# Decayed attention with the scores computed twice, and turned scores from folded queries and keys

## The chip, the cores and the metric

The kernel runs on the 8 cores of one Trainium2 chip. Each core holds the 1024 tokens of one of the two batches and returns a quarter of them; the decayed attention of this case is done in full by every core. A core has TensorE (PE; PEld is its weight load), VectorE (DVE), ScalarE (ACT), GpSimd (POOL) and SyncE (SP, which issues most DMAs). The metric is the time in microseconds of the slowest core, from one execution of the whole program; lower is better.

## What is computed

Two transformer-like layers. The change touches only the first attention, whose scores are multiplied by a decay before the softmax:

```python
q = (x @ Wq.T + bq).reshape(B, T, H, hd)      # T = 1024, H = 16 heads, hd = 8
k = (x @ Wk.T + bk).reshape(B, T, H, hd)
v = (x @ Wv.T + bv).reshape(B, T, H, hd)
scores = jnp.einsum('bqhd,bkhd->bhqk', q, k) * scale
lag = jnp.abs(idx[:, None] - idx[None, :]).astype(jnp.float32)
decay = jnp.exp(-alpha * lag * DT)            # alpha = 0.01
scores = scores * decay
attn = jax.nn.softmax(scores, axis=-1)
out = jnp.einsum('bhqk,bkhd->bqhd', attn, v).reshape(B, T, D)
```

## The kernel before, in words

`head_projections` makes queries and keys in channel-major layout, splits each into three bf16 parts that sum to the fp32 value, and stores the parts to DRAM (`q_parts`, `k_parts`). `load_queries` and `load_keys` bring them back with repetition, so that one matmul over 64 rows (`STACK`, eight products of parts by 8 channels) gives an fp32-like score. Two heads share a tile of 128 rows; keys of the other head are zero (`kpad`).

`decayed_attention` walks through 128 units. A unit is one head (`u`, 4 in a group), one block of 128 queries (`i`, 8) and one group of heads (`g`, 4). For a unit:

- PE, `scores` (L749): two matmuls of 512 columns, queries stationary, into one of two score banks.
- DVE (L827): one instruction of 1024 elements multiplies the scores by a slice of `decay` and takes the row maximum, into `weighted`.
- POOL (L730): negates the maximum, 128x1.
- ACT (L862): exp of 1024 elements in place, with the negated maximum as bias.
- PE, `turn` (L762): eight 128x128 transposes, so that keys lie on the partitions; four go to a bank that DVE copies out (`copy_a`, L811, 512 elements), four to a bank that ACT copies out (`copy_b`, L844).
- PE, `values` (L781): four fp32 matmuls of 256 columns, one for each head and each in its own 32 columns of the array, for one block of keys and a pair of query blocks.

Each engine's order is written out by hand. PE does `turn(k)`, `scores(k + 3)`, then `values` of the pair before; DVE does unit k and then the copy of unit k-2; ACT does the exp of unit k and the copy of unit k-1. The units are tied by semaphores: `scored`, `weighted`, `negmax`, `exped`, `turnedA`, `turnedB`, `copiedA`, `copiedB`. After the last unit PE finishes `values` for the last pair, ACT saves it (L849), and the next stage begins. `nc.Block()` is a section that all engines leave together. SP loads the queries and keys of later groups a group ahead.

Of the kernel before, what the change touches and what calls it, by code (L numbers as in the profile page):

```python
# [15 lines left out]
P = 128  # L16
# [14 lines left out]
HG = 4  # L31
# [15 lines left out]
STACK = TERMS * HD  # L47

# [56 lines left out]
def build(nc, att_in, ffn_in, mix_in, exp_in, row_in, x_in, out):  # L105
# [4 lines left out]
    with ctx:  # L110
# [3 lines left out]
        def sem(name):  # L114
# [28 lines left out]
        m.q_parts = nc.dram_tensor("q_parts", [NPART, NH, HD, N], BF16).ap()  # L143
        m.k_parts = nc.dram_tensor("k_parts", [NH, NPART, HD, N], BF16).ap()
        m.att_in, m.ffn_in, m.mix_in, m.exp_in, m.row_in, m.x_in = att_in, ffn_in, mix_in, exp_in, row_in, x_in
        m.part_stored = [sem(f"part{a + 1}_stored") for a in range(NPART)]
        m.queries_loaded, m.first_keys_loaded, m.keys_loaded = (
            [sem(f"{name}_loaded{h}") for h in range(HG)] for name in ("queries", "first_keys", "keys"))
# [25 lines left out]
        with nc.sbuf_tensor("ffn_tile", [P, FFN_W], F32) as m.ffn, nc.sbuf_tensor("raw", [P, NG * QB, P], F32) as m.raw:  # L174
            with nc.sbuf_tensor("attention_arena", [P, 31744], F32) as m.arena:
# [44 lines left out]
class Modulation:  # L220
# [48 lines left out]
    def squares_on_vector(self, dve):  # L269
# [5 lines left out]
        nc.vector.tensor_scalar(m.small[:, 1:2], m.a("bq"), float(HD) ** -0.5, None, ALU.mult)  # L275
# [227 lines left out]
def attention_tiles(m):  # L503
# [11 lines left out]
    t.qpair = take(2 * 2 * T // 2).bitcast(BF16).rearrange("p (u h q) -> p u h q", u=2, h=2)  # L515
    t.weighted = take(4 * T).rearrange("p (u k) -> p u k", u=4)
    t.probsT = take(2 * HG * QB * 2 * P).rearrange("p (u h k i q) -> p u h k i q", u=2, h=HG, k=QB, i=2)
    t.vstat = take(2 * QB * HG * 32).rearrange("p (u k h c) -> p u k h c", u=2, k=QB, h=HG)

    m.heads_end = at  # L520
    t.kpad = take(2 * HG * T // 2).bitcast(BF16).rearrange("p (u h k) -> p u h k", u=2, h=HG)
    t.vaug = take(NBLK * NH * (HD + 1)).rearrange("p (k h c) -> p k h c", k=NBLK, h=NH)
    t.decay = take(2 * T - P)
    assert at <= ar.shape[1], at
    return t


def attention_constants(m, pool):


    nc, t, step = m.nc, attention_tiles(m), m.pool.on(pool)

    nc.gpsimd.iota(t.decay[:, 0:T - P], pattern=[[-1, T - P]], base=T - P, channel_multiplier=1,
                   allow_small_or_imprecise_dtypes=True)
    step(nc.gpsimd.iota(t.decay[:, T - P:2 * T - P], pattern=[[1, T]], base=0, channel_multiplier=-1,
                        allow_small_or_imprecise_dtypes=True))


def gating_constants(m, pool):
# [15 lines left out]
    nc.gpsimd.tensor_copy(m.ident16[:, :], m.ident[:, :])  # L555
# [3 lines left out]
def head_projections(m, hC, mod):  # L559
# [6 lines left out]
    s_rest, s_full = m.sem("rest_ready"), m.sem("qk_full")  # L566
    summed = (s_q, s_k)
    base = N
    full = [m.arena[:, base + i * N:base + (i + 1) * N] for i in range(2)]
    rest = [m.arena[:, base + (2 + i) * N:base + (3 + i) * N] for i in range(2)]  # L570
    all_parts = m.arena[:, base + 4 * N:base + 4 * N + 2 * NPART * N // 2].bitcast(BF16).rearrange(
        "p (i a t) -> p i a t", i=2, a=NPART)
    parts = [[all_parts[:, i, j, :] for j in range(NPART)] for i in range(2)]
    assert base + 4 * N + 2 * NPART * N // 2 <= m.heads_end
    sup = lambda tile, s: tile[:, s * SUP:(s + 1) * SUP]
    half = lambda tile, s: tile[:, (s % 2) * SUP:(s % 2 + 1) * SUP]
    with nc.Block() as block:
        @block.tensor
        def _(pe):
            for s in range(NSUP):  # L580
                nc.tensor.matmul(half(m.bank[0], s), m.a("wq"), sup(hC, s), start=True, stop=True).then_inc(s_q, 1)
                nc.tensor.matmul(half(m.bank[1], s), m.a("wk"), sup(hC, s), start=True, stop=True).then_inc(s_k, 1)
# [8 lines left out]
        @block.gpsimd  # L591
        def _(pool):
            nc.gpsimd.memset(t.kpad[:, :, :, :], 0.0)
            nc.gpsimd.memset(t.vstat[:, :, :, :, :], 0.0)
            nc.gpsimd.memset(t.vaug[:, :, :, HD:HD + 1], 1.0)

        @block.scalar
        def _(act):
            for s in range(NSUP):
                for i, (bias, scale) in enumerate(((m.small[:, 1:2], float(HD) ** -0.5), (m.a("bk"), 1.0))):  # L600
                    act.wait_ge(summed[i], s + 1)
                    nc.scalar.activation(sup(full[i], s), half(m.bank[i], s), ACT.Identity, bias=bias,
# [8 lines left out]
        def _(dve):  # L611
# [11 lines left out]

            for s in range(NSUP):
# [1684 lines left out]
```

## Time and profile before

| | us |
|---|---|
| median of 3 runs | 672.95 (672.12 to 673.33) |
| the profiled execution, its own time | 674.51 |
| its span (core 7, the slowest) | 672.7 |
| attention, first score matmul to last save | 46.5 to 310.2 |
| the other seven cores' spans | 666.9 to 670.2 |

A window row shows, for a stretch, each engine's busy time with its number of instructions, then the mean granted TensorE clock as a share of 2.4 GHz. A timeline row shows start, duration, engine, line, operation, output and input, and in brackets how long the engine had been idle and what ended that. `x4` means several instructions merged in one row; an fp32 matmul is recorded as two passes, so four of them read `x8`.

### The profile page before, as it was taken

How to read it: one execution, taken by the hardware profiler on the slowest of the kernel's cores; microseconds unless marked ns; L12 is line 12 of the kernel's file. 1: busy time of each engine (PE TensorE's matmuls, PEld its weight loads, DVE VectorE, ACT ScalarE, POOL GpSimd, SP SyncE). 2: the span in 40 equal slices, each digit the busy share in tenths (PEclk: the TensorE clock that was granted, in tenths of full speed). 3: DMA queues.
4: the chain of work that ended last, by engine and by line, in shares of the span. 5: the costliest groups of instructions: out<-in, count | busy, mean ns of one | idle time of the engine just before them, and what ended most of it. 6: DMA issues, size and time to landing. Idle time of an engine off the chain costs nothing. (4 is left out here: it accounts for less than half of the span.)

```text
span 672.7 us, 9323 instructions; the slowest of 8 cores (666.9 to 672.7 us)
## 1 busy us (share of the span) xinstructions
PE 545.5 (81%) x3270; PEld 310.8 (46%) x3270; DVE 488.7 (73%) x966; ACT 411.4 (61%) x607; POOL 152.4 (23%) x219
## 2 busy tenths in 40 slices
PE   2719999999999999997449987996996527776798
PEld 2406565665655656565315654623543111111476
DVE  3738999999999999983645548455666989997432
ACT  3428888888888888884532323405845767775542
POOL 1520101101110110116001117000230147886100
PEclk9958999999999999999658996996995855555599
DMA  8341001000100000000000000000007000000000
GB/s 249 105 113 60 5 2 33 31 1 2 44 21 1 1 2 1 1 2 1 1 0 0 1 0 0 2 0 0 0 1 251 36 0 1 0 0 0 0 1 8
DMA packets 4856, 16.50 MB, mean 25 GB/s; under 512 B 1298, under 2 KB 1426, under 8 KB 4426
## 3 DMA queue, kind: packets, MB, share of 16 engines
q1 hardware_dynamic: 4090, 15.52, 7.1%
q0 software_dynamic: 720, 0.40, 0.3%
q8 instruction: 26, 0.43, 0.3%
q14 instruction: 20, 0.16, 0.1%
HBM read 14.20 MB, written 1.70 MB: 24 GB/s over the span
## 5 line engine op out<-in xcount | busy, mean ns | idle before, releaser
L827 DVE CUSTOM_DVE_ANT_0 attention_arena<-bank,attention_arena 128x1024 f32<-128x1024 f32 x128 | 156.2, 1221 | 26.8 <-PE bank L749 25.0
L862 ACT ACTIVATE attention_arena<-attention_arena,small 128x1024 f32<-128x1024 f32 x128 | 146.5, 1145 | 11.6 <-POOL small L730 10.7
L762 PE MATMUL bank<-ident,attention_arena 128*128 128x128 f32 x1024 | 142.5, 282 | 0.9 <-ACT attention_arena L862 0.9
L762 PEld LDWEIGHTS bank<-ident,attention_arena 128*128 128x128 f32 x1024 | 112.3, 142 | 53.1 <-issue 37.2
L844 ACT ACTIVATE attention_arena<-bank 128x512 f32<-128x512 f32 x128 | 76.3, 596 | 44.1 <-PE bank L762 44.1
L749 PE MATMUL bank<-attention_arena 128*128 128x512 bf16 x256 | 77.9, 387 | 18.3 <-DMA attention_arena<-q_parts 18.3
L811 DVE COPY attention_arena<-bank 128x512 f32<-128x512 f32 x128 | 87.9, 687 | 6.1 <-PE bank L762 6.1
L730 POOL TENSOR_SCALAR small<-small 128x1 f32<-128x1 f32 x128 | 26.6, 208 | 231.5 <-DVE small L827 231.5
L781 PE MATMUL bank<-attention_arena 128*32 128x256 f32 x1024 | 77.2, 389 | 0.6 <-ACT raw L849 0.6
L781 PEld LDWEIGHTS bank<-attention_arena 128*32 128x32 f32 x1024 | 22.8, 108 | 48.2 <-issue 44.8
L2032 POOL TENSOR_TENSOR mixer_arena<-mixer_arena 128x1024 f32<-128x1024 f32 x16 | 37.5, 2346 | 21.1 <-ACT mixer_arena L1975 21.1
L1986 ACT ACTIVATE bank<-mixer_arena 128x1024 f32<-128x1024 f32 x32 | 35.7, 1115 | 8.3 <-DVE mixer_arena L2016 8.3
L1948 PE MATMUL bank<-mixer_arena,ident 128*128 128x512 f32 x32 | 33.2, 1139 | 8.1 <-POOL mixer_arena L2041 8.0
L1939 PE MATMUL bank<-mixer_arena,sel_n 96*128 96x512 bf16 x32 | 16.5, 620 | 24.7 <-DVE mixer_arena L1998 13.6
L749 PEld LDWEIGHTS bank<-attention_arena 128*128 128x128 bf16 x256 | 25.1, 99 | 21.6 <-issue 20.1
L2010 DVE CUSTOM_DVE_ANT_0 mixer_arena<-bank,mixer_arena 128x768 f32<-128x768 f32 x32 | 29.4, 955 | 2.5 <-POOL mixer_arena L2032 0.2
L1566 POOL TENSOR_TENSOR scaled_low<-ffn_tile,scaled_high 128x512 fp32r<-128x512 f32 x8 | 10.3, 1290 | 75.4 <-ACT scaled_high L1627 75.4
L1350 ACT ACTIVATE scaled_n_high<-ffn_tile 128x512 fp32r<-128x512 f32 x16 | 10.1, 632 | 28.2 <-DVE ffn_tile L1322 28.1
L1322 DVE TENSOR_TENSOR ffn_tile<-ffn_n,bank 128x512 f32<-128x512 f32 x16 | 10.9, 688 | 19.3 <-PE bank L1241 19.3
L2209 ACT ACTIVATE ex_tmp<-bank,late 128x256 f32<-128x256 f32 x36 | 15.1, 470 | 14.5 <-PE bank L2165 14.3
L2244 DVE TENSOR_TENSOR ex_tmp<-ex_tmp,bank 128x512 f32<-128x512 f32 x16 | 10.3, 684 | 18.7 <-PE bank L2177 18.2
L1975 ACT ACTIVATE mixer_arena<-bank 128x1024 f32<-128x1024 f32 x16 | 16.4, 1024 | 10.9 <-PE bank L1939 10.8
(345 smaller groups left out, 898.2 us busy)
## 6 DMA issues: line engine op xcount, KB each, us to landing
late<-exp_w SPq DMA_DIRECT2D x1, 4694.5 KB, 16.7
ffn_tile<-ffn_w SPq DMA_DIRECT2D x1, 3072.0 KB, 18.8
attention_arena<-q_parts SPq DMA_DIRECT2D x32, 48.0 KB
attention_arena<-k_parts SPq DMA_DIRECT2D x13, 96.0 KB
att_tile<-att_w SPq DMA_DIRECT2D x1, 1037.0 KB, 8.5
q_parts<-attention_arena SPq DMA_DIRECT2D x3, 256.0 KB, 2.6
k_parts<-attention_arena SPq DMA_DIRECT2D x3, 256.0 KB, 3.5
xC<-x_channels SPq DMA_DIRECT2D x1, 512.0 KB, 6.6
```

The lines of the kernel that those rows point to most:

```text
L730: nc.gpsimd.tensor_scalar(negm[:, slot:slot + 1], rowmax[:, slot:slot + 1], -1.0, None, ALU.mult).then_inc(z.negmax, 1)
L749: mm = nc.tensor.matmul(score[u % 2][:, h * SUP:(h + 1) * SUP], t.qpair[:, g % 2, u // 2, i * P:(i + 1) * P], t.kpad[:, g % 2, u, h * SUP: ...
L762: mm = nc.tensor.transpose(bank[:, j * P:(j + 1) * P], t.weighted[:, u, (k0 + j) * P:(k0 + j + 1) * P], m.ident[:, :])
L781: mm = nc.tensor.matmul(pv[32 * h:32 * (h + 1), :], t.vstat[:, g % 2, kb, h, :], t.probsT[:, pair % 2, h, kb, :, :].rearrange("p i q -> p ...
L811: nc.vector.tensor_copy(t.probsT[:, pair % 2, u, 0:KB, i % 2, :], turnA[k % 2].rearrange("p (k q) -> p k q", q=P)).then_inc(z.copiedA, 1)
L827: nc.vector.tensor_tensor_reduce(t.weighted[:, u, :], score[u % 2][:, :], t.decay[:, start:start + T], 1.0, NEG, ALU.mult, ALU.max, rowmax ...
L844: nc.scalar.activation(t.probsT[:, pair % 2, u, KB:QB, i % 2, :], turnB.rearrange("p (k q) -> p k q", q=P), ACT.Copy).then_inc(z.copiedB, 1)
L862: nc.scalar.activation(t.weighted[:, u, :], t.weighted[:, u, :], ACT.Exp, bias=negm[:, slot:slot + 1]).then_inc(z.exped, 1)
L1948: nc.tensor.matmul(y, m.ident[:, :], t.g_read[:, n % 2, :, :].rearrange("p h t -> p (h t)"), start=False, stop=n == DS - 1, skip_group_che ...
L1986: nc.scalar.activation(dA[h][:, :], t.span[:, h, :], ACT.Exp, scale=t.A[:, h * DS + n:h * DS + n + 1]).then_inc(z.decayed, 1)
L2010: nc.vector.tensor_tensor_reduce(g, dA[h][:, 0:LEAD], g, 1.0, 0.0, ALU.mult, ALU.add, t.carry[:, at:at + 1]).then_inc(z.folded, 1)
L2032: nc.gpsimd.tensor_tensor(t.g[:, n % GB, 1, :], t.Bs[:, n % BB, :], t.u[:, 1, :], ALU.mult).then_inc(z.pool_driven, 1)
```

## The change

- A unit still gets `scores` and the DVE instruction with the row maximum, but its exp, its copies and its eight transposes are gone. The two score matmuls now use 64 rows each: key half 0 on rows 0 to 63, key half 1 on rows 64 to 127.
- Only the diagonal blocks of a pair of query blocks (256 of the 1024 key columns) use what DVE wrote. POOL subtracts the row maximum from them (`lower`, L897, 128x256), PE transposes them (`turn`, L996), ACT takes their exp.
- All other blocks are computed a second time, already turned (`across`, L1034): keys stationary, queries moving, 51 rows, bf16. The decay exp(-alpha (q - k)) is a factor of the query times a factor of the key. These factors are made once on POOL and ACT, multiplied in on DVE, split into parts and stored to DRAM (`qk_folded`), and loaded by `load_folded`. Three rows of the queries hold minus the row maximum in three bf16 parts, against rows of ones in the keys.
- The row maxima of 8 units become those three rows by `lines` on POOL (9 small instructions), four matmuls (`turn_lines`, L1006) and two ACT copies (`put_lines`, L1121). `spread` (L947, POOL) copies them for the second side in half of the chunks.
- Key blocks far from the query chunk need one more factor of two to a power: `scale` (L935, POOL, 128x256 bf16), for 18 of the 24 off-diagonal blocks of a group of heads, 72 in all.
- ACT (`exps`, L1111) takes the exp of 512 elements twice for each of 128 blocks b, straight from PSUM into `probsT`.
- `values` has the same number of matmuls. The 128 units stay; 8 units are one chunk (`CHUNK`) with 8 blocks. PE handles block b ten steps after unit b (`LAG`), and `values` two after that.

The core of the diff:

```diff
+            def lower(k):
+                pool.wait_ge(z.weighted, k + 1)
+                nc.gpsimd.tensor_scalar(own(k), own(k), t.rowmax[:, k % 32:k % 32 + 1], None, ALU.subtract).then_inc(z.lowered, 1)
...
+            def scale(b):
...
+                nc.gpsimd.tensor_scalar(t.scaled[:, n % SCALED], t.kf[:, g % 2, :, side, at:at + P],
+                                        t.power[:, side, c % 4, j:j + 1], None, ALU.mult).then_inc(z.keys_scaled, 1)
...
+            for k in range(UNITS + LAG):
...
+                if k < UNITS:
+                    lower(k)
+                    if k % CHUNK == CHUNK - 1:
+                        lines(k // CHUNK)
+                if 0 <= k - LAG + 2 < UNITS:
+                    scale(k - LAG + 2)
+                if k - LAG >= 0 and (k - LAG) % QB == 3:
+                    spread((k - LAG) // QB, k)
...
-                slot = k % 8
-                pool.wait_ge(z.weighted, k + 1)
-                after(pool, z.exped, k - 7)
-                nc.gpsimd.tensor_scalar(negm[:, slot:slot + 1], rowmax[:, slot:slot + 1], -1.0, None,
-                                        ALU.mult).then_inc(z.negmax, 1)
...
                 for h in range(2):
-                    mm = nc.tensor.matmul(score[u % 2][:, h * SUP:(h + 1) * SUP],
-                                          t.qpair[:, g % 2, u // 2, i * P:(i + 1) * P],
-                                          t.kpad[:, g % 2, u, h * SUP:(h + 1) * SUP], start=True, stop=True)
+                    rows = slice(KT * h, KT * (h + 1))
+                    mm = nc.tensor.matmul(score[k % 2][:, h * SUP:(h + 1) * SUP],
+                                          t.q[g % 2][rows, e, u % 2, i * P:(i + 1) * P],
+                                          t.k[g % 2][rows, e, u % 2, :], start=True, stop=True)
...
+            def across(b, s, c):
...
+                for q in range(2):
+                    for e in range(2):
+                        rows = slice(KT * e, KT * e + FOLDED)
+                        mm = nc.tensor.matmul(tiles[tile_of(b, e) % 3][:, q * 2 * P:(q + 1) * 2 * P], keys[rows, q, :],
+                                              t.qf[rows, g % 2, q, side, at:at + 2 * P], start=True, stop=True)
...
+            for k in range(UNITS + LAG + BEHIND):
+                if 0 <= k - LAG < UNITS:
+                    weights(k - LAG)
+                if k + AHEAD < UNITS:
+                    scores(k + AHEAD)
+                if 0 <= k - LAG - BEHIND:
+                    values(k - LAG - BEHIND)
...
+            def exps(b):
+                c, s = divmod(b, QB)
+                for e in range(2):
+                    after(act, z.pv_done, b + 1 - PROBS)
+                    act.wait_ge(z.filled, tile_of(b, e) + 1)
+                    nc.scalar.activation(t.probsT[:, b % PROBS, e].rearrange("p q t -> p (q t)"),
+                                         tiles[tile_of(b, e) % 3], ACT.Exp).then_inc(z.emptied, 1)
```

Ahead of the units there is more work too: `attention_constants` (POOL) makes the exponents, `fold_factors` (POOL, beside the head projections) adds a memset of 3072 elements, a tensor-scalar of 3072 and four tensor-tensors of 768; the zeroing of `kpad` goes. At the start of the attention block ACT takes four exps of 768, DVE four products of 768, and the two folded tensors are split into three parts (two copies of 1536 on ACT, twice; two subtractions on DVE; two on POOL), before POOL comes to its first `lower`.

POOL in the attention block, from the queue of its keys on. Before, nearly all of it is the negation of a maximum:

```order
L665 DMA attention_arena<-k_parts 16x1024
L730 TENSOR_SCALAR small<-small 128x1
L724 COPY attention_arena<-attention_arena 128x32x9
L730 TENSOR_SCALAR small<-small 128x1 x32
L724 COPY attention_arena<-attention_arena 128x32x9
```

And POOL now, from the third parts on (L893) over the end of the first chunk to its scaled keys: L897 is `lower`, L903 to L917 are `lines`, L935 is `scale`.

```order
L893 TENSOR_TENSOR attention_arena<-attention_arena 128x1536 x2
L897 TENSOR_SCALAR attention_arena<-attention_arena 128x256
L956 COPY attention_arena<-attention_arena 128x32x9
L897 TENSOR_SCALAR attention_arena<-attention_arena 128x256 x7
L903 TENSOR_SCALAR attention_arena<-attention_arena 128x8
L908 CAST attention_arena<-attention_arena 128x4 x2
L911 TENSOR_TENSOR attention_arena<-attention_arena 128x4 x2
L914 CAST attention_arena<-attention_arena 128x4 x2
L917 TENSOR_TENSOR attention_arena<-attention_arena 128x4 x2
L897 TENSOR_SCALAR attention_arena<-attention_arena 128x256 x4
L935 TENSOR_SCALAR attention_arena<-attention_arena 128x256
L897 TENSOR_SCALAR attention_arena<-attention_arena 128x256
```

For each unit POOL's 128x1 instruction became one of 128x256, and in most steps a second one of that size stands behind it.

PE in the steady part of the attention block; bank0 and bank1 hold scores, bank2 and the first half of bank3 the turned blocks, the second half of bank3 the output. Before:

```order
L762 MATMUL bank2<-ident,attention_arena 128x128 x8
L749 MATMUL bank1<-attention_arena 128x512 x2
L781 MATMUL bank3<-attention_arena 32x256 x4
L762 MATMUL bank3<-ident,attention_arena 128x128 x4
L762 MATMUL bank2<-ident,attention_arena 128x128 x4
L749 MATMUL bank0<-attention_arena 128x512 x2
```

And now, the last block of the first chunk, the two diagonal blocks and the first other block of the second:

```order
L1034 MATMUL bank2<-attention_arena 128x256 x4
L983 MATMUL bank1<-attention_arena 128x512 x2
L1059 MATMUL bank3<-attention_arena 32x256 x4
L996 MATMUL bank3<-ident,attention_arena 128x128 x4
L996 MATMUL bank2<-ident,attention_arena 128x128 x4
L1006 MATMUL bank2<-ident16,attention_arena 128x128 x4
L983 MATMUL bank0<-attention_arena 128x512 x2
L1059 MATMUL bank3<-attention_arena 32x256 x4
L996 MATMUL bank3<-ident,attention_arena 128x128 x4
L996 MATMUL bank2<-ident,attention_arena 128x128 x4
L983 MATMUL bank1<-attention_arena 128x512 x2
L1059 MATMUL bank3<-attention_arena 32x256 x4
```

In six steps of eight the eight transposes became four bf16 matmuls of 256 columns; in two they stay, and in one of these the four line matmuls come on top.

## Rows read from the trace of the kernel before

**Rows 1.** The profile's page, section 1: busy time, share, instructions.

```profile
PE 545.5 (81%) x3270; PEld 310.8 (46%) x3270; DVE 488.7 (73%) x966; ACT 411.4 (61%) x607; POOL 152.4 (23%) x219
```

**Rows 2.** Windows: start to end, length, busy (xcount) per engine, PEclk, DMA, GB/s.

```profile
56.00:300.00 244.00, 243.08 (x2160) 146.02 (x2158) 223.55 (x370) 203.09 (x262) 26.73 (x126) 1.00 0.04 13
```

**Rows 3.** Timeline of one step in the steady part.

```profile
150.98 0.59 PE L749 MATMUL bank<-attention_arena 128*128 128x512 bf16 x2
...
151.51 0.64 PE L781 MATMUL bank<-attention_arena 128*32 128x256 f32 x8
...
152.08 1.09 PE L762 MATMUL bank<-ident,attention_arena 128*128 128x128 f32 x8
...
153.01 0.59 PE L749 MATMUL bank<-attention_arena 128*128 128x512 bf16 x2
```

**Rows 4.** The page, section 5: busy, mean ns of one, idle before.

```profile
L827 DVE CUSTOM_DVE_ANT_0 attention_arena<-bank,attention_arena 128x1024 f32<-128x1024 f32 x128 | 156.2, 1221 | 26.8 <-PE bank L749 25.0
```

**Rows 5.** Groups of POOL's instructions by shape.

```profile
L2032 POOL TENSOR_TENSOR mixer_arena<-mixer_arena 128x1024 f32<-128x1024 f32 x16 | 37.5, 2346 | 21.1 <-ACT mixer_arena L1975 21.1
L730 POOL TENSOR_SCALAR small<-small 128x1 f32<-128x1 f32 x128 | 26.6, 208 | 231.5 <-DVE small L827 231.5
L2041 POOL TENSOR_TENSOR mixer_arena<-mixer_arena 128x512 f32<-128x512 f32 x16 | 20.3, 1268 | 2.0 <-issue 2.0
L2232 POOL TENSOR_SCALAR ex_tmp<-ex_tmp 128x512 f32<-128x512 f32 x2 | 3.0, 1520 | 9.1 <-ACT ex_tmp L2209 9.0
L594 POOL MEMSET attention_arena<- 128x2048 f32 x1 | 2.1, 2087 | 0.0
L724 POOL COPY attention_arena<-attention_arena 128x288 f32<-128x288 f32 x4 | 1.8, 449 | 0.0
```

**Rows 6.** Timelines of POOL's pair L2232, and of POOL beside DVE in the mixer.

```profile
532.94 0.60 POOL L1910 CAST mixer_arena<-mixer_arena 32x512 bf16<-32x512 f32 x1 [25.34 <-DVE mixer_arena L1875]
...
536.55 1.20 DVE L1881 SCALAR_TENSOR_TENSOR mixer_arena<-mixer_arena 128x1024 f32<-128x1024 f32 x1
536.69 1.53 POOL L1910 CAST mixer_arena<-mixer_arena 32x512 bf16<-32x512 f32 x1 [1.92 <-DVE mixer_arena L1875]
...
558.88 1.27 POOL L2041 TENSOR_TENSOR mixer_arena<-mixer_arena 128x512 f32<-128x512 f32 x1
558.90 0.96 DVE L2010 CUSTOM_DVE_ANT_0 mixer_arena<-bank,mixer_arena 128x768 f32<-128x768 f32 x1
...
635.75 3.12 POOL L2232 TENSOR_SCALAR ex_tmp<-ex_tmp 128x512 f32<-128x512 f32 x2 [8.99 <-ACT ex_tmp L2209]
```

**Rows 7.** Timeline of ACT reading two 128x512 tiles from PSUM in a row.

```profile
378.71 0.60 ACT L1339 ACTIVATE ffn_tile<-bank 128x512 f32<-128x512 f32 x1 [0.85 <-PE bank L102]
...
379.20 0.59 ACT L1341 ACTIVATE ffn_qkv<-bank 128x512 f32<-128x512 f32 x1
```

**Rows 8.** Timeline from the head projections to the first unit.

```profile
18.93 6.92 POOL L593 MEMSET attention_arena<- 128x8192 bf16 x1 [12.99 <-POOLq L477]
...
34.88 1.28 ACT L853 ACT_TABLE_LOAD   x1 [1.71 <-PEq L577]
...
36.52 1.89 ACT L856 ACTIVATE attention_arena<-attention_arena,small 128x1920 f32<-128x1920 f32 x1
...
46.49 2.00 PE L749 MATMUL bank<-attention_arena 128*128 128x512 bf16 x4 [16.25 <-DMA attention_arena<-q_parts]
```

**Rows 9.** Timeline of PE's transposes in the first unit.

```profile
51.36 1.92 PE L762 MATMUL bank<-ident,attention_arena 128*128 128x128 f32 x8
```

**Rows 10.** Windows, columns as in rows 2: the first units, and the mixer stage.

```profile
46.00:56.00 10.00, 7.45 (x26) 4.55 (x27) 6.05 (x10) 4.03 (x5) 1.26 (x5) 0.51 0.23 73
...
560.00:580.00 20.00, 15.46 (x23) 3.78 (x23) 19.43 (x33) 15.88 (x18) 15.85 (x10) 0.50 0.00 0
```

**Rows 11.** Timeline of the stage's last save.

```profile
309.84 0.38 ACT L849 ACTIVATE raw<-bank 128x256 f32<-128x256 f32 x1 [3.86 <-PE bank L781]
```

More of the change, by code:

```diff
@@ L720, in _ @@
-            for k, (g, i, u) in enumerate(units):
-                if i == 0 and u == 1:
-                    after(pool, z.pv_done, QB // 2 * (g - 1))
+            for e in range(2):
+                load_keys(m, pool, t, 0, e, m.first_keys_loaded)
+            pool.wait_ge(z.constants, POWERS)
+            step(nc.gpsimd.tensor_copy(t.power.rearrange("p s c j -> p (s c j)"), t.far16))
+            for e in range(2):
+                step(nc.gpsimd.memset(t.power[KT * e:KT * e + LINE, :, :, :], 1.0))
@@ new lines, in turn_lines @@
+            def turn_lines(c):
+                pe.wait_ge(z.lines_ready, c + 1)
+                after(pe, z.emptied, lines_tile(c) - 2)
+                tile = tiles[lines_tile(c) % 3]
+                for q in range(2):
+                    for i in range(2):
+                        mm = nc.tensor.matmul(tile[:, (2 * q + i) * P:(2 * q + i + 1) * P], t.lines[:, c % 2, q, i, :],
+                                              m.ident16[:, :], start=True, stop=True)
+                mm.then_inc(z.filled, 1)
@@ new lines, in put_lines @@
+            def put_lines(c):
+                act.wait_ge(z.filled, lines_tile(c) + 1)
+                side = 1 if c % 4 == 0 else 0
+                at = (c % 4 - 1 + side) * 2 * P
+                for e in range(2):
+                    rows = slice(KT * e, KT * e + LINE)
+                    ins = nc.scalar.activation(t.qf[rows, (c // 4) % 2, :, side, at:at + 2 * P],
+                                               tiles[lines_tile(c) % 3][rows, :].rearrange("p (q t) -> p q t", q=2), ACT.Copy)
+                ins.then_inc(z.emptied, 1)
@@ L869, in _ @@
-            copy_b(len(units) - 1)
-            save(PAIRS - 2)
-            save(PAIRS - 1)
+            nc.scalar.activation(m.rowg[:, 0:2 * E], m.row[:, at:at + 2 * E], ACT.Exp, scale=-1.0).then_inc(z.constants, 1)
+            for x in range(2):
+                act.wait_ge(z.folded, 2 + x + 1)
+                nc.scalar.activation(t.parts[:, x, 1], t.prod[:, x], ACT.Copy).then_inc(z.half2, 1)
+            act.wait_ge(m.folded_stored, FOLDED_STORED)
+            for b in range(UNITS):
+                exps(b)
+                if b % QB == 0:
+                    put_lines(b // QB)
+                if b % QB == 1 and b > QB:
+                    save(b // QB - 1)
```

490 lines of the change are left out of this document (341 added, 149 removed).

## The prediction, made before the changed kernel ran

> **What bounds the kernel now.** The page says TensorE is the busiest engine, 81% of the span [rows 1]. That is an average over stages, so I read the attention stage by itself. Between 56 and 300 us PE is busy 243.1 of 244 us at full clock, DVE 223.6, ACT 203.1, POOL 26.7 [rows 2]: the stage is PE's. The timeline gives its step: scores start at 150.98, `values` at 151.51, transposes at 152.08, the next scores at 153.01 [rows 3]. So a step is 0.52 scores, 0.57 values, 0.93 transposes, together 2.02 us, and 128 of them are 259 of the 263.7 us from the first score matmul at 46.49 [rows 8] to the end of the last save at 310.22 [rows 11]. Nothing outside the stage depends on the change except through when it ends: I take all later stages at their length of before.
>
> **PE after the change.** Scores are two matmuls of 512 columns on separate halves of the rows. If the two halves run side by side, the 0.43 us of columns in the slot of 0.52 become 0.21, a slot of 0.30. `across` has as many columns (4 x 256), so again 0.30, or 0.52 if serial. A step with `across` is then 0.30 + 0.30 + 0.57 = 1.17, serial 1.61. The two diagonal steps of a chunk keep 0.93 of transposes: 1.80 and, with 0.21 for the line matmuls, 2.01; serial 2.02 and 2.23. Means over eight steps: (6 x 1.17 + 1.80 + 2.01) / 8 = 1.35 us, serial 1.74. No row has two row halves at once, but column groups do overlap: `values` runs eight passes of 256 columns in a slot of 0.57, while eight transposes of 128 columns take 0.93 [rows 3]. I take 1.35.
>
> **ACT and DVE after.** ACT loses the exp of 1024 and the copy, and gets two exps of 512 from PSUM; two such reads start 0.49 us apart [rows 7]. With two line copies and a save per chunk: 0.98 + (0.98 + 0.38) / 8 = 1.15 us. DVE keeps L827, 1.22 us [rows 4], and loses its copy: 1.22.
>
> **POOL after.** This engine now works on tiles. Per unit it has a `lower` of 128x256, and 72 times a `scale` of the same size. The trace has the form tensor-scalar at two sizes: 0.208 us for one element and 1.520 for 512 [rows 5]; the line through both gives 0.86 for 256. Neighbours overlap by 0.04 (L2032 into L2041), or have a gap of 0.08 (the pair of L2232 takes 3.12 [rows 6]), so 0.82 to 0.94 from start to start; I take 0.88. Bounds further out: the COPY row has 0.449 for 288 elements [rows 5], which makes some 0.41 for 256; upward, POOL beside a DVE instruction with two SBUF inputs went from 0.60 to 1.53 [rows 6], a factor of 2.5. I set that aside in the middle of the stage, since DVE's only work there is L827, and the same kind of instruction (L2010) left POOL's L2041 at its usual 1.27 [rows 5, 6].
>
> Smaller items: `lines` is nine small instructions of some 0.2 with four waits of its own, 2.3 us by estimate from L730; sixteen of them 36.8. `spread`, two copies of 512 elements of 0.60 [rows 6] and their waits, 1.7; eight, 13.6. L956, 4 x 0.45. Up to the last `lines`, 128 `lower` and 66 `scale` are issued: 194 x 0.88 = 170.7. The sum is 170.7 + 36.8 + 13.6 + 1.8 = 222.9 us, 1.74 per unit. That is above PE's 1.35, DVE's 1.22 and ACT's 1.15: **POOL becomes the bound.** Behind a late `lower` wait the transposes, behind these in PE's queue the scores, and behind them DVE; but scores of unit k+2 need only what POOL did in step k-2, so POOL itself finds its input ready. A seventh of the stage is bought back, not a third.
>
> **The way to the first unit.** Before, the head projections began at 18.9 and the attention block at about 34.9 [rows 8]. POOL's part of that section now has memsets of 3072 and 2048 (5.2 us, by 2.09 for 2048), a tensor-scalar of 3072 (7.9, by the same line as above), four tensor-tensors of 768 (1.8 each between the 1.27 and 2.35 of rows 5; 7.2) and small ones (1.3): 21.6, and some more for DVE's two-input instructions beside it. The section is left together, so the block starts at about 41.5 instead of 34.9, 6.6 us later. In the block, ACT loads its table (1.28), takes four exps of 768 (3.6) and copies the first parts (two of 1.7), the decay's exp follows (1.9) and then the second parts (3.4); with the wait for DVE's products between them, DVE can start units at about 54, and POOL, after the second parts and two subtractions of 1536 at 3.4 each, its first `lower` at about 62. A wait for the folded tensors' round trip through DRAM near the third scaled block adds about 1.7. Before, the first unit's DVE work began near 48. Queries and keys (12 and 8 DMA issues) land inside this stretch: no cost.
>
> **The sum.** 62.2 + 1.7 + 222.9 = 286.8 for the last `lines`. Then eight blocks remain for PE and ACT: turned lines 0.5, the second diagonal step 1.4, six steps of some 1.3, two last `values` 1.2 and the save 0.8: 11.7. The stage ends at 298.5 instead of 310.2, a gain of 11.7 us. From the profiled execution's 674.5 that leaves 662.8; its run was 1.5 above the median of 672.95, so I predict 661.
>
> **Rivals.**
>
> POOL's tile instructions are cheap (B). If a one-input instruction costs what COPY does, 0.41, POOL needs 194 x 0.41 + 52 = 132 us, 1.03 per unit, and PE is the bound with 1.35, some 1.4 with the exchange of three PSUM tiles between PE and ACT. The section ahead shortens by 4: first `lower` at 58, first chunk through at 64, then 128 x 1.4 and 2: 245, or 65 us sooner, 608. For it: memset and copy run near 1.0 to 1.2 ns per element [rows 5]. Against it: both L2232 rows have 1.52 for 512, and are of the very form. The Trainium skill, page GPSIMD Engine Reference, section 4.1, says that one-input work on GpSimd is about line-rate; that would be this rival, and the L2232 row speaks against it. Between the two, at 0.65 per instruction, some 635.
>
> POOL's instructions are dear (C, slower). The forecast's gain is gone when a tile instruction costs 0.88 + 11.7 / 194 = 0.94 us, the top of what the L2232 pair allows. A pointer scalar, bf16 operands, and up to three semaphore waits on each `scale` are in no row. At 1.05 the time is 33 higher: 694.
>
> PE falls to 1.2 GHz (D, slower). Now PE waits for POOL in each step. In the mixer, PE is busy 15.5 of 20 us and the granted clock is 0.50 throughout; in the first units it is 0.51 [rows 10]. At that clock eight transposes took 1.92 instead of 1.09 [rows 9, 3], and a mean step would be (6 x 0.43 + 2 x 1.71 + 0.43) / 8 + 0.43 + 1.1 = 2.33. With a third to a half of the stage there, 128 x 0.59 / 2 = 38: some 695. Against it: at 2.33 PE would be without a pause, and a PE without a pause is what rose to 1.00 in rows 2.
>
> Row halves don't run side by side (E). PE at 1.74 meets POOL at 1.74, and their waits add: some 1.85 per unit, 14 more, 675. The Trainium skill, TensorE: Matmul & The Clock Gate, part 3, states that matmuls in different row groups run at the same time; by that E falls away and the sum stays.
>
> **Chances.** The forecast (POOL near 0.88) 0.50, of it 0.44 faster, 0.03 the same, 0.03 slower. B 0.16, between A and B 0.08, both faster. C 0.10 and D 0.10, slower. E 0.06, 0.02 the same and 0.04 slower. About 0.2% is what a measurement of this kernel can tell from no change. Faster 0.68, same 0.05, slower 0.27. The range takes in B below and the times of C and D above, 602 to 697; the forecast's own range, by 0.82 to 0.94, is 649 to 673.
>
> **What would show it.** L897 and L935 near 0.86 us, POOL busy over 90% between 70 and 285 us with hardly an idle time that ends on DVE, DVE and ACT near 70%. PE's idle times end on POOL (`lowered`, `keys_scaled`, `lines_ready`). The pair L983 takes a slot near 0.3, clock near 1.0. The attention block begins near 41, the first L897 near 62. I am wrong if L897 is near 0.4, if POOL waits for DVE in each unit, if PEclk is 0.5 in the middle of the stage, or if the first `lower` starts after 70.

## The result, and the profile after

The changed kernel takes 693.54 us (median, 692.57 to 694.34) beside 673.14 us for the kernel before on the same chip: a ratio of 1.0305, with a 95% interval of 1.0287 to 1.0323. It is slower by 20.4 us, where 661 was predicted. The profiled execution has a span of 692.5 us on core 6; the other cores lie between 684.3 and 691.0. Some executions of a kernel fall into a slower state, in which the cores of one die show a lower clock; medians and ratios here leave them out.

The page's section 1 of the changed kernel, to be read beside [rows 1]:

```profile
PE 485.9 (70%) x2952; PEld 241.2 (35%) x2952; DVE 425.4 (61%) x845; ACT 371.0 (54%) x648; POOL 371.5 (54%) x491
```

PE lost 60 us of work, DVE 63, ACT 40; POOL gained 219. The windows of the steady part answer to [rows 2] (columns as there):

```profile
96.00:300.00 204.00, 165.47 (x1682) 71.39 (x1682) 131.56 (x218) 137.40 (x257) 187.05 (x314) 0.91 0.13 41
```

POOL is busy 187.05 of 204 us, PE 165.47 where it had been busy without a pause. The two groups of POOL that carry the new work (the page, section 5: busy, mean ns, idle before):

```profile
L897 POOL TENSOR_SCALAR attention_arena<-attention_arena 128x256 f32<-128x256 f32 x128 | 118.0, 928 | 18.8 <-DVE attention_arena L1100 17.3
...
L935 POOL TENSOR_SCALAR attention_arena<-attention_arena 128x256 bf16<-128x256 bf16 x72 | 66.8, 929 | 15.4 <-DMA attention_arena<-qk_folded 12.4
```

A `lower` (L897) or `scale` (L935) takes 0.93 us, 0.91 from start to start. Where PE doesn't wait for POOL and its clock is full, a step is nearly what the prediction made of it. The timeline of one such step, up to the start of the next, answers to [rows 3]:

```profile
189.35 0.39 PE L1034 MATMUL bank<-attention_arena 51*128 51x256 bf16 x4
...
189.56 0.39 PE L983 MATMUL bank<-attention_arena 64*128 64x512 bf16 x2
...
189.89 0.64 PE L1059 MATMUL bank<-attention_arena 128*32 128x256 f32 x8
...
190.56 0.40 PE L1034 MATMUL bank<-attention_arena 51*128 51x256 bf16 x4
```

Four products of 256 columns on two row halves take 0.39 us, two score products of 512 take 0.39, and the next step begins 1.21 us after the last.

The start of the stage answers to [rows 8]. First the head projections, on POOL, DVE and SP (timeline):

```profile
22.12 8.22 POOL L609 TENSOR_SCALAR raw<-raw,row 128x3072 f32<-128x3072 f32 x1
...
22.45 6.71 DVE L703 TENSOR_TENSOR attention_arena<-attention_arena 128x512 f32<-128x512 f32 x1
...
37.61 0.74 SPq L729 DMA_DIRECT2D q_parts<-attention_arena  x1
```

Then the attention block, up to the first scaled keys:

```profile
55.27 12.40 SPq L855 DMA_DIRECT2D qk_folded<-attention_arena  x6
...
62.72 1.03 PE L983 MATMUL bank<-attention_arena 64*128 64x512 bf16 x4 [34.86 <-DMA attention_arena<-k_parts]
...
64.82 0.95 POOL L897 TENSOR_SCALAR attention_arena<-attention_arena 128x256 f32<-128x256 f32 x1 [1.17 <-DVE attention_arena L1100]
...
69.35 1.03 PE L983 MATMUL bank<-attention_arena 64*128 64x512 bf16 x4 [5.59 <-DMA attention_arena<-q_parts]
...
71.43 0.92 POOL L897 TENSOR_SCALAR attention_arena<-attention_arena 128x256 f32<-128x256 f32 x1 [4.36 <-DVE attention_arena L1100]
...
80.51 0.75 SPq L773 DMA_DIRECT2D attention_arena<-qk_folded  x1
...
96.14 0.93 POOL L935 TENSOR_SCALAR attention_arena<-attention_arena 128x256 bf16<-128x256 bf16 x1 [12.43 <-DMA attention_arena<-qk_folded]
```

Read it backwards. POOL stands still for 12.4 us before 96.14 because the folded tensors haven't landed. SP could issue their loads only at 80.51, since it waited 12.8 us (SP's waits) for the six stores that it had issued up to 67.67.

In the steady part POOL waits for DVE a few times. One of these places, with what PE did just before (timelines of PE and POOL):

```profile
108.16 1.86 PE L996 MATMUL bank<-ident,attention_arena 128*128 128x128 f32 x8
...
112.05 0.92 POOL L897 TENSOR_SCALAR attention_arena<-attention_arena 128x256 f32<-128x256 f32 x1 [1.32 <-DVE attention_arena L1100]
```

The end of the stage (timelines of POOL, PE and ACT); the last save ends at 329.49:

```profile
313.81 4.53 POOL L935 TENSOR_SCALAR attention_arena<-attention_arena 128x256 bf16<-128x256 bf16 x5
...
314.79 0.61 PE L1034 MATMUL bank<-attention_arena 51*128 51x256 bf16 x4 [2.25 <-POOL attention_arena L935]
...
316.34 1.88 PE L996 MATMUL bank<-ident,attention_arena 128*128 128x128 f32 x8
...
329.10 0.39 ACT L1127 ACTIVATE raw<-bank 128x256 f32<-128x256 f32 x1 [0.76 <-PE bank L1059]
```

**The account.** The prediction had the stage end at 298.5; it ended 31.0 us later. By its own terms POOL would have come to the point that the trace has at 96.14 (one chunk, one set of lines and four more `lower` after 62.2, and the 1.7 for the round trip) at 77.2: 18.9 us are lost in the start. From there to the end of the last `lines`, at 313.81, it took 217.7 us where the terms give 209.6: 8.1. The tail took 15.7 instead of 11.7: 4.0. These are the times of core 6, the slowest; on the other cores the stage ended between 323.1 and 329.9.

### The profile page after: what moved, and what is told of

The parts are those of the page before. It is cut to its first block and busy times, and to the rows that moved or that the text cites. A ratio compares the mean times of both kernels' runs of the same rounds, so it can differ in the third digit from the quotient of the medians.

```text
span 692.5 us, 9144 instructions; the slowest of 8 cores (684.3 to 692.5 us)
## 1 busy us (share of the span) xinstructions
PE 485.9 (70%) x2952; PEld 241.2 (35%) x2952; DVE 425.4 (61%) x845; ACT 371.0 (54%) x648; POOL 371.5 (54%) x491
## 5 line engine op out<-in xcount | busy, mean ns | idle before, releaser
L1111 ACT ACTIVATE attention_arena<-bank 128x512 f32<-128x512 f32 x256 | 140.2, 596 | 104.6 <-PE bank L1034 59.7
L897 POOL TENSOR_SCALAR attention_arena<-attention_arena 128x256 f32<-128x256 f32 x128 | 118.0, 928 | 18.8 <-DVE attention_arena L1100 17.3
L1059 PE MATMUL bank<-attention_arena 128*32 128x256 f32 x1024 | 87.5, 416 | 0.5 <-ACT raw L1127 0.3
L983 PE MATMUL bank<-attention_arena 64*128 64x512 bf16 x256 | 55.1, 426 | 45.2 <-DMA attention_arena<-k_parts 34.9
L1034 PE MATMUL bank<-attention_arena 51*128 51x256 bf16 x384 | 39.4, 284 | 54.3 <-POOL attention_arena L935 31.6
L935 POOL TENSOR_SCALAR attention_arena<-attention_arena 128x256 bf16<-128x256 bf16 x72 | 66.8, 929 | 15.4 <-DMA attention_arena<-qk_folded 12.4
L1034 PEld LDWEIGHTS bank<-attention_arena 51*128 51x128 bf16 x384 | 12.1, 95 | 99.2 <-POOL attention_arena L935 50.8
L996 PE MATMUL bank<-ident,attention_arena 128*128 128x128 f32 x256 | 43.3, 324 | 0.0
L996 PEld LDWEIGHTS bank<-ident,attention_arena 128*128 128x128 f32 x256 | 34.3, 166 | 16.5 <-ACT attention_arena L1111 12.8
L1059 PEld LDWEIGHTS bank<-attention_arena 128*32 128x32 f32 x1024 | 20.8, 111 | 41.5 <-ACT attention_arena L1111 19.0
L983 PEld LDWEIGHTS bank<-attention_arena 64*128 64x128 bf16 x256 | 13.2, 98 | 56.3 <-issue 36.8
```

The lines of the kernel that those rows point to most:

```text
L897: nc.gpsimd.tensor_scalar(own(k), own(k), t.rowmax[:, k % 32:k % 32 + 1], None, ALU.subtract).then_inc(z.lowered, 1)
L935: nc.gpsimd.tensor_scalar(t.scaled[:, n % SCALED], t.kf[:, g % 2, :, side, at:at + P], t.power[:, side, c % 4, j:j + 1], None, ALU.mult).t ...
L983: mm = nc.tensor.matmul(score[k % 2][:, h * SUP:(h + 1) * SUP], t.q[g % 2][rows, e, u % 2, i * P:(i + 1) * P], t.k[g % 2][rows, e, u % 2, ...
L996: mm = nc.tensor.transpose(tile[:, (2 * q + i) * P:(2 * q + i + 1) * P], own(k)[:, s * P:(s + 1) * P], m.ident[:, :])
L1034: mm = nc.tensor.matmul(tiles[tile_of(b, e) % 3][:, q * 2 * P:(q + 1) * 2 * P], keys[rows, q, :], t.qf[rows, g % 2, q, side, at:at + 2 * P ...
L1059: mm = nc.tensor.matmul(pv[32 * h:32 * (h + 1), :], t.vstat[:, g % 2, j, h, :], t.probsT[:, b % PROBS, h // 2, h % 2, :], start=(s == 0), ...
```

## Experiments

Ratios are to the kernel before in the same comparison (medians of 673.0 to 674.0 us). "The changed kernel" is 693.5.

| kernel | us, median | ratio, 95% interval |
|---|---|---|
| a1_half_lower | 660.6 | 0.982 (0.979 to 0.984) |
| a2_no_scale | 638.1 | 0.948 (0.945 to 0.951) |
| a3_extra_act | 691.7 | 1.029 (1.025 to 1.033) |
| e1_score_halves_serial | 712.4 | 1.055 (1.049 to 1.061) |
| c1_factors_on_act | 687.5 | 1.019 (1.014 to 1.024) |
| c2_early_folded | 705.0 | 1.047 (1.041 to 1.054) |
| c3_stores_16 | 692.2 | 1.027 (1.024 to 1.029) |
| c5_one_copy_each | 682.1 | 1.013 (1.010 to 1.015) |
| b1_scale_on_act | 656.3 | 0.975 (0.973 to 0.977) |
| d1_all_three | 658.9 | 0.977 (0.972 to 0.981) |
| d2_combined | 646.1 | 0.958 (0.956 to 0.961) |
| d3_combined | 637.4 | 0.947 (0.943 to 0.951) |

### Is POOL the bound of the steady part?

Half the columns of each `lower`:

```diff
-                nc.gpsimd.tensor_scalar(own(k), own(k), t.rowmax[:, k % 32:k % 32 + 1], ...
+                nc.gpsimd.tensor_scalar(own(k)[:, 0:P], own(k)[:, 0:P], t.rowmax[:, k % 32:k % 32 + 1], ...
...
-                                         tiles[tile_of(b, e) % 3], ACT.Exp).then_inc(z.emptied, 1)
+                                         tiles[tile_of(b, e) % 3], ACT.Exp,
+                                         scale=0.0 if s == 1 else 1.0).then_inc(z.emptied, 1)
```

> The changed kernel, but POOL's lower works on 128 of its 256 columns (so part of the diagonal blocks is not lowered, and the exp of the second diagonal block is taken with scale 0 to stay finite). Theory T, POOL is the bound from the first scaled key on: its 128x256 instruction of 0.93 us becomes one of some 0.57, 116 of them lie in the steady part, so 40 us are saved: 653, and POOL stays above 80% busy there. Rival P, PE (or its clock, or the exchange of PSUM tiles with ACT) sets the step and POOL's idle is small by chance: 688 to 693.

It took 660.6 us, 32.9 less. The instruction fell by 0.32 us (the page, section 5), not by the expected 0.36:

```profile
L897 POOL TENSOR_SCALAR attention_arena<-attention_arena 128x128 f32<-128x128 f32 x128 | 76.8, 606 | 23.9 <-DVE attention_arena L1100 22.4
```

128 x 0.32 = 41, of which 33 reached the end, less than the 40 expected; POOL's waits for DVE grew from 17.3 to 22.4 us. No scaling at all:

```diff
-    return j < 2 * c - 1 or j > 2 * c + 2
+    return False
```

> The changed kernel without scale: the far key blocks are used as they were loaded, so their weights are wrong. T: POOL loses 72 instructions of 0.93, 66 us, and needs 1.25 us per unit; the next bound is near it (DVE 1.15 to 1.22, ACT and PE exchange tiles at 1.20), so 56 us are saved: 638. P: under 5 us saved, 689 to 693.

638.1 us, as expected: 55.4 less, for 72 instructions of 0.93 (67 us). Added work on ACT in place of removed work on POOL (`t.spare` is memory of its own):

```diff
                     act.wait_ge(z.filled, tile_of(b, e) + 1)
+                    if e == 0:
+                        nc.scalar.activation(t.spare[...], tiles[tile_of(b, e) % 3][:, 0:256], ACT.Copy)
```

> The changed kernel with one more ACT copy of 128x256 from PSUM in each block, into a spare tile (all of the computation is kept). It takes 0.26 us from start to start, 33 us in sum. T: it lies in ACT's idle time beside POOL: 0 to 8 us slower, 694 to 702. Rival X, ACT or its exchange with PE is the bound: 33 us slower, 727.

691.7 us, no slower than the changed kernel (the intervals of the two ratios overlap), while ACT's busy time in the steady window rose from 137.4 to 166.2 of 204. So POOL's work is on the path and ACT's is not. PE, tried with the row halves taken away:

```diff
-                                          t.q[g % 2][rows, e, u % 2, i * P:(i + 1) * P],
-                                          t.k[g % 2][rows, e, u % 2, :], start=True, stop=True)
+                                          t.q[g % 2][0:KT, e, u % 2, i * P:(i + 1) * P],
+                                          t.k[g % 2][0:KT, e, u % 2, :], start=True, stop=True)
```

> Both halves of a score product read rows 0 to 63, so that they can't run side by side; the second half's scores are those of the wrong keys. In the changed kernel a pair took 0.38 to 0.40 us. If only the row halves make that possible the pair takes 0.65 to 0.75, PE gets some 40 us more work in all. If POOL is the bound of the steady part, as my theory has it, the time stays within 4 us of the changed kernel (692 to 697); if PE's order is what sets it, 715 to 735.

712.4 us: 18.9 more, between the two expectations, so "within 4 us" was wrong. At full clock the pair took 0.59 instead of 0.39 (0.65 to 0.75 was expected), which shows that the row halves are what lets it run side by side. Part of the price is the clock: its mean from 96 to 300 us is 0.83 instead of 0.91. The windows (columns as in rows 2) show PE at work almost without a pause and yet at a granted clock of 0.55, then 0.72, then 1.00; from 183.34 on PE has no pause at all:

```profile
183.00:190.00 7.00, 6.66 (x42) 1.76 (x42) 3.01 (x5) 3.26 (x6) 6.61 (x16) 0.55 0.00 0
190.00:197.00 7.00, 7.00 (x50) 3.60 (x46) 3.15 (x6) 3.97 (x8) 4.77 (x6) 0.72 0.01 2
197.00:204.00 7.00, 7.00 (x76) 2.46 (x78) 6.18 (x11) 5.63 (x12) 6.26 (x13) 1.00 0.06 25
```

In the first of them the same four `across` products took 0.61 and a pair of scores 1.06. POOL is the bound of the changed kernel's steady part, but PE is near behind: 0.2 us more per step, and the slow stretches at the halved clock, come through, and POOL's waits for DVE behind the first scaled keys go from 10.6 to 27.8 us. How the price divides between the longer pair and the clock no run separates. Nor does all of it lie in the attention: on the profiled core, which took 21.8 us longer, the stage ended only 12.5 us later, and the rest came behind it, at a lower clock (0.74 instead of 0.82 in the 100 us that follow the stage).

### What the start costs

POOL's long multiplication moved to ACT's idle time:

```diff
-    step(nc.gpsimd.tensor_scalar(factors, factors, m.r("alpha"), None, ALU.mult))
+    pool.wait_ge(m.act.sem, m.act.count + 1)
...
         def _(act):
+            factors = t.factors.rearrange("p x s t -> p (x s t)")
+            m.act.on(act)(nc.scalar.activation(factors, factors, ACT.Copy, scale=m.r("alpha")))
```

> Same computation; POOL's 8.22-us multiplication of the factors by alpha, the one that starts at 22.12 in the changed kernel, is done by ACT instead, in its idle 3.6 us before the first projection. Theory S (the start-up lost 18.9 us, and POOL's long instruction is one piece of it: it keeps DVE's two-input instruction beside it at 6.71 us, and all later parts and their stores queue behind): that instruction falls back to under 1 us, the first store is issued near 32 instead of 37.61, the block starts near 41 instead of 46.4, and the whole moves by 5 us: 688.5. Theory R (the start is hidden under what follows, since the folded tensors are waited for anyway and the loss sits in POOL's steady instructions): 692 to 694.

687.5 us, 6.1 less. The timeline of DVE and SP in this kernel:

```profile
24.14 1.83 DVE L705 TENSOR_TENSOR attention_arena<-attention_arena 128x512 f32<-128x512 f32 x1
25.90 1.69 DVE L703 CAST attention_arena<-attention_arena 128x512 bf16<-128x512 f32 x1
...
31.11 0.69 DVE L705 TENSOR_TENSOR attention_arena<-attention_arena 128x512 f32<-128x512 f32 x1
31.72 0.46 DVE L703 CAST attention_arena<-attention_arena 128x512 bf16<-128x512 f32 x1
...
32.21 0.74 SPq L731 DMA_DIRECT2D q_parts<-attention_arena  x1
```

The subtraction that had taken 6.71 us beside POOL's 8.22 takes 1.83 beside POOL's shorter instructions and 0.69 beside none; the first store leaves 5.4 us earlier, and POOL's first `scale` starts at 89.83, 6.3 us earlier. The Trainium skill, page "SBUF — State Buffer", section "SBUF: two separate sides", says that a DVE instruction with two SBUF inputs and a GpSimd instruction that reads SBUF take a shared pair of ports in turn, each for its whole length. The three durations agree with it, though not to the end: the subtraction of 6.71 us ended at 29.16, POOL's multiplication at 30.34.

The casts between the subtractions have one input, and they are held up too: 1.69 us beside POOL's tensor-tensors, 0.46 beside none. In the kernel before, the first of them took 4.36 beside POOL's memset of 6.92 [rows 8] (timeline of DVE, before):

```profile
21.78 4.36 DVE L615 CAST attention_arena<-attention_arena 128x512 bf16<-128x512 f32 x1 [4.37 <-ACT attention_arena L602]
```

Next, the first group's folded tensors stored ahead of the rest and waited for alone:

```diff
-                    sp.dma_start(m.qk_folded[x, :, a]..., t.parts[:, x, a]...).then_inc(m.folded_stored, 16)
-            sp.wait_ge(m.folded_stored, FOLDED_STORED)
+                    store(x, a, 0, 2, m.x_loaded)             # heads 0 to 3: 2 groups of 16 rows
+                    store(x, a, 2, NH // 2, m.folded_stored)  # the rest: 6 groups of 16 rows
+            sp.wait_ge(m.x_loaded, 16 + FOLDED_STORED)
...
-                nc.gpsimd.tensor_scalar(t.scaled[:, n % SCALED], t.kf[:, g % 2, :, side, at:at + P],
+                nc.gpsimd.tensor_scalar((t.scaled if g else t.early)[:, n % SCALED], t.kf[:, g % 2, :, side, at:at + P],
```

> Same computation; the folded tensors of the first group of heads get a place of their own, their 32 of 128 rows are stored first and waited for alone (in the changed kernel SP waited 12.8 us for all six stores, and POOL then 12.4 us for the loads). Theory S: the load is issued near 68 instead of 80.5, POOL's wait of 12.4 us goes or falls below 3 us, and the time falls by 9 to 12 us: 681 to 684. Theory R (steady POOL work alone explains the loss, the wait at the start is made up later): 691 to 694. A third case: the load lands no earlier because the queues still carry the other stores and the plain loads; then the wait keeps over 8 us and the time is 688 to 693.

705.0 us: 11.4 more, outside all three cases. (`scale` writes the first group's keys to `t.early`, but `across` still reads them from `t.scaled`, so the weights are wrong; instructions, shapes and transfers are those intended, and the time is read for them alone.) SP needed 23.16 us for the twelve stores instead of 12.40 for six, and the first `scale` started 8.2 us later (timelines of SP and POOL):

```profile
55.91 23.16 SPq L856 DMA_DIRECT2D qk_folded<-attention_arena  x12
...
104.34 0.93 POOL L944 TENSOR_SCALAR raw<-attention_arena 128x256 bf16<-128x256 bf16 x1 [20.88 <-DMA attention_arena<-qk_folded]
```

The windows of the changed kernel and then of this one, while the folded parts are stored (the last two columns are the share of the 16 DMA engines that is busy, and GB/s):

```profile
64.00:68.00 4.00, 0.00 (x0) 0.00 (x0) 1.87 (x4) 0.00 (x0) 2.25 (x3) 0.50 0.50 172
```

```profile
65.00:80.00 15.00, 6.09 (x21) 1.23 (x22) 11.29 (x21) 0.00 (x0) 9.53 (x19) 0.50 0.30 106
```

A store of 8 groups of 16 rows keeps the share at 0.50; cut into 2 and 6 groups, at 0.30. It looks as if the number of engines were the number of groups, which is tested by a layout in which the 128 rows lie one behind the other:

```diff
-        m.q_parts = nc.dram_tensor("q_parts", [NH // 2, NPART, HD, 2, N], BF16).ap()
-        m.qk_folded = nc.dram_tensor("qk_folded", [2, NH // 2, NPART, HD, 2, 2, SIDE], BF16).ap()
+        m.q_parts = nc.dram_tensor("q_parts", [NPART, NH // 2, HD, 2, N], BF16).ap()
+        m.qk_folded = nc.dram_tensor("qk_folded", [2, NPART, NH // 2, HD, 2, 2, SIDE], BF16).ap()
...
-                    sp.dma_start(m.qk_folded[x, :, a].rearrange("x d q s t -> x (d q) (s t)"),
+                    sp.dma_start(m.qk_folded[x, a].rearrange("x d q s t -> (x d q) (s t)"),
```

> Same computation; the DRAM tensors q_parts and qk_folded are laid out with the part ahead of the pair of heads, so that the 128 rows of one store lie one behind the other in DRAM and the store is one list of 128 rows rather than 8 groups of 16. In the changed kernel the DMA share stood at 0.50 to 0.54 with 170 to 185 GB/s all through the stores, and at 0.25 to 0.31 with some 100 GB/s in the run that split them into 2 and 6 groups, as if a store ran on as many engines as it has groups. Theory W (so it is): the share goes to 0.7 or more while the folded parts are stored, SP's wait of 12.8 us for them falls to 3 to 6 us, POOL's of 12.4 us at 96 us with it, and the time falls by 6 to 10 us from the changed kernel's: 684 to 688. Theory M (memory or the cores beside it set 180 GB/s): share and wait stay, 692 to 695.

The mechanism is there, the gain is not: 692.2 us. The windows of this kernel:

```profile
55.00:60.00 5.00, 0.00 (x0) 0.00 (x0) 0.32 (x2) 2.60 (x2) 3.77 (x3) 0.50 0.97 333
...
64.00:68.00 4.00, 0.23 (x2) 0.13 (x4) 0.07 (x2) 0.00 (x0) 1.27 (x2) 0.50 0.25 99
```

All engines are busy at 333 GB/s, and the stores are waited for until 73.33 rather than 80.51. But the share then falls to 0.25 and 0.14 with SP still waiting 10.4 us, and the first scaling starts at 93.36 rather than 96.14. The loads had made two or three copies of 8 rows in one DMA, so 2 or 3 groups; each copy got its own DMA:

```diff
-            sp.dma_start(t.q[...][at:at + n * HD, ...], src.unsqueeze(0).broadcast_to([n, HD, 2 * T]))...
+            for i in range(n):
+                sp.dma_start(t.q[...][at + i * HD:at + (i + 1) * HD, ...], src)...
```

> Same computation; on top of the store layout measured before (692.2 us), every load that repeated a tensor of 8 rows two or three times in one DMA is issued as two or three DMAs of 8 rows. In the run with the store layout the DMA share was 0.97 while the folded parts were stored but fell to 0.25 and 0.14 behind them, SP still waited 10.4 us and the loads took 12 us after their issue. Theory W2 (a load with 3 copies runs on 3 engines, those engines have the backlog, and everything with a piece on them queues behind): with 8 groups a load spreads over 8 engines, SP's wait falls below 4 us, POOL's first scaling starts 7 to 10 us earlier than at 93.4, at the price of more issues (24 instead of 12 for the folded group), and the time is 682 to 686. Theory L (what remains is latency of DRAM and of issue): the waits stay and the added issues cost, 693 to 697.

682.1 us, 11.4 less than the changed kernel, and the loads run at about the share of 8 engines (windows; then POOL's timeline):

```profile
76.00:80.00 4.00, 1.91 (x9) 1.07 (x7) 2.09 (x4) 1.40 (x3) 0.27 (x1) 0.77 0.53 93
80.00:84.00 4.00, 0.00 (x0) 0.00 (x0) 0.00 (x0) 0.00 (x0) 0.00 (x0) 0.66 0.50 91
...
85.56 0.93 POOL L937 TENSOR_SCALAR attention_arena<-attention_arena 128x256 bf16<-128x256 bf16 x1 [9.29 <-DMA attention_arena<-qk_folded]
```

SP's wait for the stores is 4.3 us instead of 12.8 (just above the 4 expected), and the first scaling starts at 85.56 instead of 96.14. Of these 10.6 us, 2.3 come from an earlier first `lower` (62.52), 4.4 from the wait for the second pair's queries, which is gone, and 3.1 from the wait for the folded keys, 9.3 instead of 12.4. The Trainium skill, page "DMA: Bandwidth & Descriptors", section "Why a DMA increments its semaphore by 16 and not by 1", gives the rule: a DMA uses the largest number of engines up to 16 that divides the slowest dimension of both its sides. Shares of 0.50 for 8 groups, 0.97 for 128 rows and 0.50 to 0.53 for 8 rows agree with it.

### A version that beats both

ACT takes the scaling, three units ahead of its use:

```diff
-                nc.gpsimd.tensor_scalar(t.scaled[...], t.kf[...], t.power[...], None, ALU.mult)...
+                nc.scalar.activation(t.scaled[...], t.kf[...], ACT.Copy, scale=t.power[...])...
```

> The changed kernel, same computation, with the 72 scaled keys made by ACT (activation Copy with a scale per partition) instead of POOL. T: POOL 1.25 us per unit, ACT 1.15 + 0.56 x 0.35 = 1.35, which becomes the bound: (1.70 - 1.38) x 116 = 37 us less than the changed kernel: 656, faster than before. P or X: ACT's 25 us come on top, 693 to 718.

656.3 us, 37.2 less, and below the kernel before. ACT needs 0.51 us for what took POOL 0.93. With the start-up edits on top:

> Same computation; the scaling of far keys on ACT (measured alone: 656.3 us) together with the two start-up edits of the runs beside it. If the costs add, as theory S has it, 656.3 - 5 - 11 = 640 us. If ACT or PE have become the bound of the steady part, or the wait at the start only changes its name (the stores whose memory the probabilities take over are now the late ones), 648 to 655.

658.9 us: the gain of the factors on ACT was eaten by the split stores (SP issued them until 74.4, and ACT waited for them until 86.99).

> Same computation; the scaling of far keys on ACT (656.3 alone), the factors on ACT (6.1 us won alone) and the store layout of the run beside it. By theory W 656.3 - 6 - 8 = 642 us, by theory M 650 us. The run with three other start-up edits gave 658.9, since its split stores were the slower ones; if the steady part on ACT and PE takes back what the start gives, 650 to 656.

646.1 us, between the two theories; the gains measured apart, 37.2 + 6.1 + 1.3, give 648.9.

> Same computation; the loads of the run beside it in the combined kernel (scaling and factors on ACT, store layout; 646.1 us). By W2 637 to 640 us, by L 646 to 650 us.

637.4 us, ratio 0.947 (0.943 to 0.951). The gains measured apart, 37.2 + 6.1 + 11.4 = 54.7, give 638.8. In its steady part ACT and PE are both busy over 90% of the time, POOL 78%, and the granted clock is 0.99:

```profile
80.00:255.00 175.00, 160.20 (x1782) 69.44 (x1774) 138.49 (x228) 164.48 (x337) 136.42 (x259) 0.99 0.19 47
```

## Why the prediction was wrong

- **POOL becomes the bound: right.** Busy 187 of 204 us; a1 and a2 move the time with POOL's work, a3 shows that ACT's is covered.
- **PE's terms: right at full clock.** Row halves run side by side (0.39 for both kinds), the step is 1.21 against 1.17. DVE's 1.22 and ACT's 0.59 per exp stood as well. The Trainium skill's rule on row groups (page "TensorE: Matmul & The Clock Gate", part 3), by which rival E falls away, agrees with the 0.39 and with e1's 0.59.
- **A tile instruction at 0.88: too low by 0.033.** It was 0.913 from start to start (the 217.7 us less 11.0 of idle time, fifteen `lines`, eight `spread` and three copies of 0.42, over 182 instructions), inside the range given and just short of the 0.94 at which rival C begins. Over the 182 that is 6.1 us. `lines` (1.88 by the timeline instead of 2.3) and `spread` (1.37 instead of 1.7) were dearer on paper than in fact, 6.3 and 2.6 us the other way.
- **"POOL itself finds its input ready": not quite.** POOL stood idle for 11.0 us between 96.14 and 313.81, 10.6 of them waiting for DVE. With the three figures above, 6.1 - 6.3 - 2.6 + 11.0 = 8.2, this closes the 8.1 there. Nearly all of it came in four pairs of waits, one pair for each group of heads, and each time the chain was the same: PE had stood still for POOL's `scale` (2.51 us), the eight transposes behind that took 1.86 to 1.97 us at the low clock instead of 1.09, and the next scores, DVE and POOL queued behind them.
- **The tail of 11.7: 15.7.** POOL had five `scale` left behind the last `lines` (4.53 us from 313.81), PE waited 2.25 us for one of them, and the transposes of the last chunk took 1.88 at the low clock. The sum had counted PE and ACT only, and PE at full clock.
- **The start: the step that failed.** "The section is left together, so the block starts at about 41.5" took POOL's instructions for what ends the section. They did take the 21.6 us, to 39.25. But DVE's subtraction was held up beside them, the first store left at 37.61 instead of 30.32 before, and SP issued the last at 45.65: the block began at 46.4. Part of this was made up inside the block, and the first `lower` came 2.6 us late. "Queries and keys land inside this stretch: no cost" and "adds about 1.7" both priced transfers by counting issues. The second pair of heads waited for its queries until 69.35, 4.4 us for POOL, and the round trip cost 12.4 us, not 1.7. One more term was at nothing: without `scale` between them the first units go at DVE's pace, 1.14 us apart and not 0.88, which makes 1.3. Together 18.9 us, more than the whole predicted gain of 11.7; the 12.1 of the steady part and the tail would by themselves have brought it to about zero. c1 and c5 bring the first scaling forward by 6.3 and 10.6 us and the time down by 6.1 and 11.4; from the first scaling to the last `lines` they take 216.9 and 215.4 us, nearly the 217.7 of the changed kernel.
- **The rivals.** None of them was it. B would have had 0.41 per instruction, and it was 0.93 for 256 columns. The rule named with it, that one-input work on GpSimd is about line-rate (the Trainium skill, page "GPSIMD Engine Reference", section 4.1), doesn't agree with the 0.93. C named the right engine, with too little to turn the sign by itself (6.1 of 31.0 us). D came only in small part: it needed a third to a half of the stage at the halved clock, and a mean of 0.91 is, by estimate, a fifth of the steady part. The signal that was to show a late start, a first `lower` after 70, stayed silent: it came at 64.82, and the loss came behind it. The range of 602 to 697 held the time; the forecast's own range did not.
- **Two slips in its arithmetic.** The line through 0.208 and 1.520 gives 8.1 for 3072 elements, not 7.9 (measured: 8.22), and the COPY row, 0.449 for 288 elements, is 1.56 ns for each, not 1.0 to 1.2. Neither carries the error.

What stays open: how much of the steady 8.1 us, and of e1's price, is the clock. It has a hand in POOL's waits for DVE, but no run held the clock and changed nothing else.

## What to carry to other kernels

Where a change adds a round trip through DRAM, price it by bytes over the engines that each DMA will really use, look at the share of busy DMA engines in the stretch (0.50 or 0.25 need not mean idle engines, it can be a full queue on some of them), and add what is queued ahead of it; counting issues is not enough. Where a change gives POOL long instructions, list DVE's instructions between SBUF tiles in the same stretch, casts as well as those with two inputs, and who waits for those. And a new bound of 0.93 us per tile on one engine is worth a look at the others first: ACT did the same tile in 0.51.

## What the runs showed of the hardware that was not expected

- The time of a POOL tensor-scalar with a pointer scalar goes by columns and not by bytes: 0.93 us for 256, in f32 and in bf16 alike, 0.61 for 128, 8.22 for 3072.
- A DVE tensor-tensor of 512 columns with both inputs in SBUF took 0.69 us alone, 1.83 beside POOL's tensor-tensors of 768, and 6.71 beside a POOL instruction of 8.22. A DVE cast of 512 columns took 0.46 alone, 1.69 beside the tensor-tensors, and 4.36 beside POOL's memset of 6.92.
- How a DMA's rows are grouped sets the engines it uses: 172 GB/s for 8 groups of 16 rows, 106 for 2 and 6 groups, 333 for 128 rows, in windows in which the same bytes are stored (other transfers included).
- PE, busy 6.66 of 7 us, was granted 0.55 of its clock in one stretch, 0.72 in the next, busy 7.00 of 7, and 1.00 in the third (e1). A PE without a pause is no promise of full clock.
